# A loop of half a graph instead of two graphs on ScalarE in a four-layer graph kernel

**Profiler page.** How to read it: one execution, slowest core, us unless ns; L and a number is a source line. 1 busy time by engine, 2 the same in 40 slices (tenths; PEclk the granted TensorE clock), 3 DMA queues, 4 the chain that set the end, 5 groups by cost and what they waited for, 6 DMA issues and landing times.

```text
span 3025.4 us, 98521 instructions
## 1 busy us (share of the span) xinstructions
PE 2629.1 (87%) x19792; PEld 2452.4 (81%) x20130; DVE 2573.6 (85%) x10517; ACT 2786.7 (92%) x18627; POOL 2734.8 (90%) x7515
## 2 busy tenths in 40 slices
PE   5888699888888888889888888888898888888897
PEld 4766488888888888888888888888888888888887
DVE  4877399888888888889888888888898888888898
ACT  3888599999999999999999999999999999999998
POOL 2556599999999999999999999999999999999998
PEclk9999799999999999999999999999999999999999
DMA  3343200000000000000000000000000000000000
GB/s 96 112 125 95 62 6 8 8 8 7 8 9 9 8 9 6 8 9 8 9 8 6 9 8 8 9 6 8 9 8 9 8 6 9 8 8 8 6 8 7
DMA packets 117454, 58.04 MB, mean 19 GB/s; under 512 B 32064, under 2 KB 115520, under 8 KB 117056
## 3 DMA queue, kind: packets, MB, share of 16 engines
q1 hardware_dynamic: 117056, 54.69, 6.6%
HBM read 35.78 MB, written 18.87 MB: 18 GB/s over the span
## 4 chain that ended last, share of the span: by engine, by line
ACT 50%; POOL 29%; issue 10%; PE 7%; DVE 2%; DMA 1%; SPq 0%; POOLq 0%; ACTq 0%; DVEq 0%
ACT junk L717 38%; POOL hid L842 28%; ACT hida L708 6%; PE psum L559 4%; ACT sd L725 2%; ACT y L588 2%; PE psum L400 1%; ACT att L625 1%; DVE acc L1099 1%; PE psum L552 1%; DMA c_kept<-c 0%; PE psum L487 0%; POOL fin L848 0%; PE psum L520 0%; PE psum L433 0%
## 5 line engine op out<-in xcount | busy, mean ns | idle before, releaser
L842 POOL TENSOR_SCALAR hid<-ab 128x128 f32<-128x128 f32 x7168 | 2500.2, 368 | 79.8 <-PE psum L559 77.8
L717 ACT ACTIVATE junk<-psum 128x128 f32<-128x128 f32 x8192 | 2396.8, 615 | 68.5 <-PE psum L559 62.2
L717 ACT ACTIVATION_READ_ACCUMULATOR junk<-psum 128x1 f32 x8192 | 2328.8, 548 | 0.0
L1099 DVE SCALAR_TENSOR_TENSOR acc<-psum,wt,acc 128x128 f32<-128x128 f32 x8064 | 2159.1, 335 | 0.0
L559 PE MATMUL psum<-w2c,hid 128*128 128x128 f32 x14336 | 1960.9, 278 | 215.4 <-DVE acc L1099 162.8
L559 PEld LDWEIGHTS psum<-w2c,hid 128*128 128x128 f32 x14336 | 1963.4, 195 | 66.4
L552 PE MATMUL psum<-cb,ones 128*128 128x512 bf16 x1727 | 667.5, 386 | 82.1 <-DVE acc L1099 59.9
L708 ACT ACTIVATE hida<-ab 128x128 f32<-128x128 f32 x1024 | 525.8, 737 | 0.0
L552 PEld LDWEIGHTS psum<-cb,ones 128*128 128x128 bf16 x2048 | 200.8, 98 | 353.9 <-DVE acc L1099 334.2
L1071 DVE RECIPROCAL rs<-sd 128x16 f32<-128x16 f32 x512 | 129.7, 253 | 320.1 <-ACT sd L725 317.0
L725 ACT ACTIVATE sd<-ss,eps_c 128x16 f32<-128x16 f32 x512 | 311.5, 608 | 43.0 <-issue 43.0
(11 more groups left out here) (124 smaller groups left out, 1217.5 us busy)
## 6 DMA issues: line engine op xcount, KB each, us to landing
cb<-c_kept SPq DMA_DIRECT2D x512, 10.5 KB
c_kept<-c SPq DMA_DIRECT2D x48, 128.0 KB, 3.1
xq<-in_x_dram SPq DMA_DIRECT2D x16, 256.0 KB, 2.8
adjq<-in_adj_dram SPq DMA_DIRECT2D x16, 256.0 KB, 2.9
x_all<-in_x_dram SPq DMA_DIRECT2D x16, 256.0 KB, 3.4
adj_all<-in_adj_dram SPq DMA_DIRECT2D x16, 256.0 KB, 3.8
adjr<-in_adj_dram SPq DMA_DIRECT2D x16, 256.0 KB, 2.8
a_kept<-ats SPq DMA_DIRECT2D x16, 256.0 KB, 2.4
```

What stands on the lines that cost most here:

```text
L717: last = nc.scalar.activation(junk[:, slot * J + m, :], z_of(c, m), ACT.Square, accum_out=ss[:, slot, m:m + 1])
L842: last = nc.gpsimd.tensor_scalar(hid[:, h % HR, m, :], ab[:, buf, 0, :], BIG, ab[:, buf, 1, j:j + 1], ALU.min, ALU.max)
L1099: nc.vector.scalar_tensor_tensor(out=a, in0=z_of(c, m), scalar=wt[:, slot, m:m + 1], in1=before, op0=ALU.mult, op1=ALU.add).then_inc(s_acc, 1)
```

**Starting point.**

- median of 3 runs: 3030.03 us (3026.58 to 3032.16)
- the profiled execution: 3027.22 us, span 3025.4 us
- ScalarE busy: 2786.7 us (92%)
- GpSimd busy: 2734.8 us (90%)
- TensorE busy: 2629.1 us (87%)
- VectorE busy: 2573.6 us (85%)
- chain that ended last: ScalarE 50%, GpSimd 29%, issue 10%, TensorE 7%
- mean granted clock: 0.975

**Computes.**

```python
def _L3_gnn_ref(x, adj, W1, b1, W2, b2, gamma, beta):
    hi = jnp.einsum('bsh,hk->bsk', x, W1[:H])
    hj = jnp.einsum('bsh,hk->bsk', x, W1[H:])
    h = jax.nn.relu(hi[:, :, None, :] + hj[:, None, :, :] + b1)
    y = jnp.einsum('bijk,kl->bijl', h, W2) + b2
    y = _layernorm(y, gamma, beta)
    out = jnp.einsum('bij,bijh->bih', adj, y)
    return out
...
x = _layernorm(x + _L3_gnn_ref(x, adj, ...), axis=-1)
```

**Patch.** ScalarE's loop over pairs of graphs becomes a loop over graphs with an inner loop of two passes, each of half a graph (four chunks). The buffer and the column of the rectifiers' operands, constants in the program before, now follow from a loop register. The wait for the loaded `ab` is written for both buffers in every half graph. `finish_deviation` of the graph before moves from behind chunk 5 to behind the last square of chunk 7, and VectorE's last two steps of the finish move from (chunk 6, j 3) and (chunk 7, j 3) to (7, 4) and (7, 8).

```diff
+    HALF = 4
...
-            def relus(b, c, buf, loaded=None):
-                if loaded is not None:
-                    act.wait_ge(s_ab2[buf], loaded)
+            def loaded(n):
+                act.wait_ge(s_ab2[0], (n // 2) * 32 + 32)
+                free(act, s_ab2[1], ((n + 1) // 2) * 32)
+
+            def relus(half, i):
+                buf = (half // 2) % 2
+                at = buf * (2 * P) + (half % 2) * (HALF * J)
+                a_of = ab[:, :, :, :].rearrange("p b t n -> p (b t n)")
                 for m in range(AJ):
-                    j = c * J + PJ + m
-                    last = nc.scalar.activation(hida[:, c % AR, m, :], ab[:, buf, 0, :], ACT.Relu,
-                                                bias=ab[:, buf, 1, j:j + 1])
+                    last = nc.scalar.activation(hida[:, i % AR, m, :], a_of[:, bass.ds(buf * (2 * P), P)], ACT.Relu,
+                                                bias=a_of[:, bass.ds(at + (P + i * J + PJ + m), 1)])
                 last.then_inc(s_hida, 1)
...
-            def edge_graph(b, buf, next_loaded, first=False, last=False):
-                for c in range(CHUNKS):
-                    g = b * CHUNKS + c
-                    if not (first and c == 0):
-                        squares(g, c, range(EARLY))
-                        deviation(g - 1, c - 1)
-                        squares(g, c, range(EARLY, RELU_AT))
-                    if c + AHEAD < CHUNKS:
-                        relus(b, c + AHEAD, buf)
+            def half_graph(half, first=False, last=False):
+                for i in range(HALF):
+                    g = half * HALF + i
+                    if not (first and i == 0):
+                        squares(g, i, range(EARLY))
+                        deviation(g - 1, i - 1)
+                        squares(g, i, range(EARLY, RELU_AT))
+                    if i + AHEAD < HALF:
+                        relus(half, i + AHEAD)
                     elif not last:
-                        relus(b + 1, c + AHEAD - CHUNKS, 1 - buf, next_loaded if c + AHEAD == CHUNKS else None)
-                    if not (first and c == 0):
-                        squares(g, c, range(RELU_AT, J))
-                    if c == 5 and not first:
-                        finish_deviation(b - 1)
+                        if i + AHEAD == HALF:
+                            loaded((half + 1) // 2)
+                        relus(half + 1, i + AHEAD - HALF)
+                    if not (first and i == 0):
+                        squares(g, i, range(RELU_AT, J))
...
-            edge_graph(0, 0, 32, first=True)
-            edge_graph(1, 1, 64)
-            with act.Fori(1, GRAPHS // 2 - 1) as p:
-                edge_graph(p * 2, 0, p * 32 + 32)
-                edge_graph(p * 2 + 1, 1, p * 32 + 64)
-            edge_graph(GRAPHS - 2, 0, (GRAPHS // 2) * 32)
-            edge_graph(GRAPHS - 1, 1, None, last=True)
+            half_graph(0, first=True)
+            half_graph(1)
+            with act.Fori(1, GRAPHS - 1) as b:
+                with act.Fori(0, 2) as h:
+                    half_graph(b * 2 + h)
+                finish_deviation(b - 1)
+            half_graph(2 * GRAPHS - 2)
+            half_graph(2 * GRAPHS - 1, last=True)
+            finish_deviation(GRAPHS - 2)
...
-            FINISH = {0: 0, 3: 1, 4: 2, 6: 3, 7: 4}
-
-            FINISH_AFTER = 3
+            FINISH = {(0, 0): 0, (3, 3): 1, (4, 3): 2, (7, 4): 3, (7, 8): 4}
...
-                            if c in FINISH and FINISH[c] == 2 and m == FINISH_AFTER and not first:
+                            if FINISH.get((c, m)) == 2 and not first:
...
-                        if c in FINISH and m == (0 if FINISH[c] == 0 else FINISH_AFTER) and not first:
-                            finish(b - 1, FINISH[c])
+                        if (c, m) in FINISH and not first:
+                            finish(b - 1, FINISH[c, m])
```

More of the change, by code:

```diff
@@ L733, in _ @@
             AHEAD = 2
-            def edge_graph(b, buf, next_loaded, first=False, last=False):
-                for c in range(CHUNKS):
-                    g = b * CHUNKS + c
-                    if not (first and c == 0):
-                        squares(g, c, range(EARLY))
-                        deviation(g - 1, c - 1)
-                        squares(g, c, range(EARLY, RELU_AT))
-                    if c + AHEAD < CHUNKS:
-                        relus(b, c + AHEAD, buf)
-                    elif not last:
-                        relus(b + 1, c + AHEAD - CHUNKS, 1 - buf, next_loaded if c + AHEAD == CHUNKS else None)
-                    if not (first and c == 0):
-                        squares(g, c, range(RELU_AT, J))
-                    if c == 5 and not first:
-                        finish_deviation(b - 1)
+            def half_graph(half, first=False, last=False):
[7 more added lines that the diff above has]
+                        relus(half, i + AHEAD)
+                    elif not last:
+                        if i + AHEAD == HALF:
[3 more added lines that the diff above has]
+                        squares(g, i, range(RELU_AT, J))
             normalise(2, y2, LAST, s_x3)
-            for c in range(AHEAD):
-                relus(0, c, 0, 32 if c == 0 else None)
+            loaded(0)
+            for i in range(AHEAD):
+                relus(0, i)
             squares(0, 0, range(J // 2))
```

**After the run.** Change in run time: -3.3%.

The changed kernel takes 2927.64 us (median of 4 runs, 2923.92 to 2941.34) against 3029.24 us before: ratio 0.9673, 95% interval 0.9645 to 0.9700. The profiled execution of it took 2941.34 us (span 2939.5 us), at the slow end of its runs, so the two profiles stand 86 us apart.

The account below looks back on a forecast made before the run. ScalarE's gaps at its loop's jump and GpSimd's pace were taken to share the limit, at 41.28 us per graph. A gain of 74 us less 18 us for register work gave 56 us: 2974 us, between 2950 and 3035 us.

Parts of the forecast that it names:

- the deduction of 18 us for register work: ScalarE's sequencer: address registers at 0.1 us per rectifier, 1.6 us per graph, overrun its lead by 0.6 us; a quarter taken back.
- the gain of 74 us: Edge phase: without the gaps a graph falls from 41.28 us to GpSimd's 40.09 us, 1.19 us over 62 graphs.
- The gaps as loading of code after the jump: ScalarE's two-graph loop: two gaps per pass, 2.57 us, are code loading; a half-graph body that stays loaded has none.
- GpSimd's pace as the new floor: Edge phase: once ScalarE's gaps go, GpSimd's 40.09 us per graph between finish products remains.
- The finish moved for nothing: ScalarE's finish root after chunk 7's squares still comes ahead of VectorE's step that needs it: no gain given.
- The rival: ScalarE's inner loop: a gap stays at each jump, 1 us more per graph, about 3090 us; slower had chance 0.18.

Follow-up runs that it names:

- the second series: The changed kernel, unedited, run once more on another chip against the kernel before: 2937.33 us beside 3020.24 us, ratio 0.9727.

**Why the prediction was right in its cause and too small in its size.**

The main cause of the gain is that two idle gaps at each jump back of ScalarE's two-graph loop are gone. With only the finish moved and the two-graph loop kept, the kernel took 3029.76 us against 3028.62 us; with a body of one graph and a gap of 1.23 us per graph it took 2994.07 us; with the inner loop of half a graph and no such gap, 2927.64 us. With GpSimd's load cut in both, so that ScalarE leads, the long loop's pass took 82.37 us and two graphs of the nested loops 78.88 us.

Two terms of the prediction's sum failed: the deduction of 18 us for register work, where nothing was to be deducted, and the gain of 74 us before it, which was 91 us in the loop. The second holds a loss that the prediction doesn't name, the dips of TensorE's clock behind the gaps.

- **The gaps as loading of code after the jump.** Forecast, and as far as the runs go, right. The jump's own instruction takes 45 ns in the long loop and 42 and 50 ns in the nested ones, so the jump isn't the cost. Packets of code fell from 387 to 176, and rose to 482 with the one-graph body, which jumps back twice as often as the two-graph one. With GpSimd's part taken out, ScalarE loads 7 packets per pass of the two-graph loop, the first two of them inside the two gaps, and none per pass of the nested ones. The time follows what ScalarE loses and not the packets alone: with GpSimd's load cut it takes 39.44 us per graph without gaps, and against that it loses nothing with the half-graph body, 1.41 us with the one-graph body (40.85 us) and 1.75 us with the two-graph body (82.37 / 2), and the times are 2927.64, 2994.07 and 3029 us. How much code ScalarE keeps wasn't measured. The Trainium skill, Runtime: NRT & Kernel Launch, section Instruction fetch mechanics, says that most engines hold two 16 KiB pages and read ahead only in sequence, and that a jump to a page outside them stalls the engine for a fetch; by that rule, the traces agree that the half-graph body (173 instructions per pass by the trace) has no gap and the two-graph body (632) has. The one-graph body (339, with a gap) doesn't decide for or against it, as no run shows where its pages begin.
- **GpSimd's pace as the new floor, 40.09 us per graph.** Right: the products lie 40.01 us apart in the loop after, and GpSimd's idle time before its rectifiers went from 79.8 us to 0.0 us.
- **The gain of 74 us before deductions.** Too small by 17 us. It set a mean over all 64 graphs, 41.28 us, against a distance in the loop. The mean holds distances outside the loop, which have no gap, and the last of them is only 34.0 us. Like with like, the loop's jumps before lie (2935.1 - 526.5) / 29 = 83.06 us apart, 41.53 us per graph, and after 40.01 us: 1.52 us per graph over 60 graphs in the loop, 91 us. Means against means give (41.28 - 39.90) x 63 = 87 us, the 86 us between the profiles.
- **The clock behind the gaps.** Not in the prediction. In the 29 passes TensorE is left short of work after the jump, busy 3.0 to 3.2 us of the first 5.1 us (4.9 us after the same jump in the kernel after). In 22 of them its granted clock then stands at half (1.2 of 2.4 GHz) for 3.4 or 6.8 us. The 7 passes at full clock take 81.88 us, those with 3.4 us at half 82.97 us, those with 6.8 us 84.09 us. So of the 91 us, the gaps alone make 30 x (81.88 - 80.02) = 56 us, and the clock that falls after them 30 x (83.06 - 81.88) = 35 us. Without the gaps no graph of the loop has a dip. Why some passes escape one isn't known.
- **The deduction of 18 us for register work.** Its price per rectifier was about right, and the room was wrong. The 1240 instructions on the rectifiers' line have a median of 54 ns, but some take up to 201 ns: by the trace they sum to 1.66 us per graph, against the 1.6 us assumed, and all of ScalarE's register work grew from 1.35 to 3.86 us per graph. The prediction read a lead of about 1 us per graph from a square's time growing by 0.12 us per chunk; in fact 2.5 us more fitted in. With GpSimd's load cut, so that any cost of ScalarE's would show, ScalarE took 39.44 us per graph with the register addresses, and 39.44 us with constant ones in graphs without a jump. How large the room is wasn't measured. Two rectifiers take 0.58 us of the stream in both kernels.
- **The finish moved for nothing.** Right: ratio 0.9999 (0.9980 to 1.0019) for it alone.
- **The rival, a gap at every jump of the inner loop.** It didn't come in the change. A gap of some 0.46 us does follow each of the inner loop's jumps, but it is a wait for GpSimd's tiles: with GpSimd's load cut it is gone. The rival was near all the same: with the inner loop written out a gap came at every jump, and the kernel took 66 us more.

With 91 us and no deduction the forecast would have been about 2938 us, which the second series (2937.33 us) meets; the rest down to 2927.64 us is spread between series and wasn't explained.

**What to carry to other kernels.**

When an engine that shares the limit shows idle time released by nothing at its loop's jump, shorten the body, by an inner loop if need be. The price is register work, which cost nothing here (2.5 us more per graph) because the sequencer ran ahead of its engine. Don't stop at the first shorter body: with one graph ScalarE still lost 1.3 us at each jump (40.73 against 39.44 us per graph, both at full clock), with half a graph nothing. Measure the floor and the time that is to fall to it in the same stretch, jump to jump, since a mean over the whole kernel holds a cheaper beginning or end. And look at TensorE's granted clock behind each gap of another engine: here it made more than a third of the loss.

**What the runs showed that was not expected.**

**A loop can fetch its code anew at every pass and lose nothing.** The changed kernel still has 176 packets of code; with 16 instructions fewer in GpSimd's two-graph body (8 tiles per graph left out) 25 are left (the page's section 3):

```profile
q14 instruction: 25, 0.20, 0.0%
```

So GpSimd's loop fetched some 151 packets over its 31 passes, 4.9 per pass, yet its graphs with and without a jump both take 40.01 us (1501.71 to 1541.72 without one, 1541.72 to 1581.73 with the jump near 1560 us). The likely reason, not tested, is that it has work queued there: one of its tiles takes 380 ns from start to end, queueing included. With the one-graph body on ScalarE a tile takes 368 ns, and gaps show. But the average doesn't settle it: in the kernel before it is 368 ns too, with as many packets of GpSimd's, and there are only 5 such gaps, of up to 0.4 us. GpSimd's waits with the one-graph body on ScalarE (us in total, times, longest):

```profile
POOL hid L850 <- issue: 23.7, 29, 1.1
```

That is 29 gaps of up to 1.1 us in 31 passes, each 3.4 to 3.8 us after GpSimd's jump. The packets tell that code is fetched, and only the timeline tells whether it costs.

**Code packets of two engines add up.** 387 before, 236 with GpSimd's body shortened, 176 with ScalarE's, 25 with both: 151 are GpSimd's and 211 are ScalarE's, 7.0 for each of its 30 passes.
